# Edge counts by groups of 4 destinations, four chunks compared at once, 28 tiles by counts

**Profiler page.** How to read it: one execution, slowest core, us unless ns; L and a number is a source line. 1 busy time by engine, 2 the same in 40 slices (tenths; PEclk the granted TensorE clock), 3 DMA queues, 4 the chain that set the end, 5 groups by cost and what they waited for, 6 DMA issues and landing times.

```text
span 1684.2 us, 26071 instructions
## 1 busy us (share of the span) xinstructions
PE 1326.1 (79%) x7551; PEld 953.2 (57%) x7551; DVE 1221.7 (73%) x4846; ACT 450.3 (27%) x951; POOL 743.0 (44%) x731
## 2 busy tenths in 40 slices
PE   0366556787889999989899779960099999999996
PEld 0254223454556677767677668850056776677664
DVE  5995999998989999998987168881115654465436
ACT  1455201111222333323323245420032122212220
POOL 2546754777677777777777000006501211121012
PEclk9878898999989999999999888755599999999998
DMA  7256433444833333333333371015302022211200
GB/s 229 93 176 211 107 71 57 88 88 107 257 87 102 100 100 98 98 98 101 101 101 101 100 241 50 25 53 188 98 4 89 24 82 90 86 51 66 92 6 8
DMA packets 158508, 165.28 MB, mean 98 GB/s; under 512 B 76502, under 2 KB 134032, under 8 KB 157614
## 3 DMA queue, kind: packets, MB, share of 16 engines
q1 hardware_dynamic: 125982, 83.24, 16.6%
q0 software_dynamic: 30928, 79.61, 15.9%
q10 hardware_dynamic: 1472, 0.96, 0.3%
HBM read 118.09 MB, written 49.09 MB: 99 GB/s over the span
## 4 chain that ended last, share of the span: by engine, by line
PE 40%; DVE 23%; SPq 12%; POOL 11%; issue 9%; DMA 4%; ACT 1%; DVEq 0%; POOLq 0%; ACTq 0%
PE pH L942 13%; PE pR L955 12%; SPq L522 8%; DVE rows L1278 8%; POOL gath L724 8%; DVE rows L1276 5%; PE pR L893 2%; POOL slot_table L743 2%; PE pT L771 2%; PE pR L790 2%; PE pR L819 2%; PE pR L820 2%; SPq L518 1%; PE pG L910 1%; DMA res_table<-gath 1%
## 5 line engine op out<-in xcount | busy, mean ns | idle before, releaser
L724 POOL DMA_INDIRECT gath<-xn_table,stage x518 | 546.6, 1055 | 208.8 <-issue 151.1
L1278 DVE TENSOR_SCALAR rows<-key,stage 128x392 f16<-128x392 f16 x1508 | 500.3, 332 | 0.0
L1276 DVE TENSOR_SCALAR rows<-lane,stage 128x128 f16<-128x128 f16 x1508 | 370.5, 246 | 3.9 <-PE pT L804 2.6
L819 PE MATMUL pR<-res,rows 128*128 128x257 f16 x1176 | 266.8, 274 | 0.7 <-DVE sums L1327 0.7
L820 PE MATMUL pR<-res,rows 128*128 128x256 f16 x1176 | 266.4, 273 | 0.0
L757 POOL DMA_INDIRECT out_rows<-res,stage x64 | 70.6, 1103 | 398.5 <-DVE res L1519 338.2
L804 PE MATMUL pH<-rows 128*128 128x392 f16 x785 | 167.6, 348 | 75.9 <-DVE rows L1278 75.8
L1022 ACT ACTIVATE rows<-pH 128x392 f16<-128x392 f32 x190 | 92.3, 498 | 344.6 <-PE pH L804 344.2
L804 PE MATMUL pT<-rows 128*128 128x392 f16 x723 | 150.7, 338 | 37.6 <-DVE rows L1278 37.4
L804 PEld LDWEIGHTS pH<-rows 128*128 128x128 f16 x785 | 75.9, 102 | 137.5 <-DVE rows L1278 81.6
L743 POOL DMA_INDIRECT slot_table<-rows,slot_ix x49 | 49.0, 1000 | 234.3 <-DVEq L1481 219.7
(11 more groups left out here) (188 smaller groups left out, 1933.2 us busy)
## 6 DMA issues: line engine op xcount, KB each, us to landing
gath<-xn_table,stage POOLq DMA_INDIRECT x518
gath<-in_L_ffn_w SPq DMA_DIRECT2D x8, 1024.0 KB, 6.3
res<-in_L_ffn_w SPq DMA_DIRECT2D x8, 1024.0 KB, 7.5
slot_table<-fill SPq DMA_DIRECT2D x1, 7930.0 KB
stage<-slot_table SPq DMA_DIRECT2D x8, 910.0 KB
rows<-in_x SPq DMA_DIRECT2D x6, 1024.0 KB, 12.8
xn_table<-res SPq DMA_DIRECT2D x6, 1024.0 KB
rows_table<-rows SPq DMA_DIRECT2D x6, 1024.0 KB, 7.1
```

Source lines behind the costliest of these rows:

```text
L724: nc.gpsimd.indirect_dma_start(gath[:, (j % SLOTS) * COLS + k % COLS, 0:2 * D], None, xn_table, bass.IndirectOffsetOnAxis(ap=src_ix[:, k:k ...
L819: nc.tensor.matmul(pD[:, 0:CNT], of, pieces[:, h, D:D + CNT], start=first, stop=False)
L1276: nc.vector.tensor_scalar(hot[:, at + h, 0:P], lane16[:, :], lane_dup[:, b % 2, c + h:c + h + 1], None, ALU.is_equal)
L1278: done = nc.vector.tensor_scalar(hot[:, at + h, P:HOT], key16[:, :], key_dup[:, b % 2, c + h:c + h + 1], None, ALU.is_equal)
```

**Timings so far.**

| what | value |
|---|---|
| median of 3 runs | 1687.28 us (1681.61 to 1688.46) |
| the profiled execution | 1685.93 us, span 1684.2 us |
| TensorE busy | 1326.1 us (79%) |
| VectorE busy | 1221.7 us (73%) |
| GpSimd busy | 743.0 us (44%) |
| ScalarE busy | 450.3 us (27%) |
| mean granted TensorE clock | 0.911 |

**Reference program.**

```python
# x: (6250, 256) f32; src, dst: (200000,) int32; dst is sorted and crowds at low numbers (6250 * u**2)
msg_sum = segment_sum(x[src], dst, num_segments=n)
deg = segment_sum(ones, dst, num_segments=n)
agg = msg_sum / maximum(deg, 1.0)[:, None]
f = gelu(agg @ W_l.T + b_l + x @ W_r.T)
f = (f - mean(f)) * rsqrt(var(f) + 1e-5) * ln_gamma + ln_beta
# residuals, then layer norm, top-1 of 8 experts with capacity, 256 -> 1024 -> 256, residual
```

**Modification.** The first 28 tiles go by counts, and 21 by gathers. A group has 4 destinations, so a key has 196 values. Two groups share a PSUM bank side by side, and ScalarE copies them out in one instruction. One VectorE instruction compares four chunks; the lane and key values are stored four times each for that. The one-hots lie in a ring of 8 places of 4 chunks (3 places of 8 before). SyncE loads 32 groups a tile, with one semaphore a tile, where all tiles from the fourth on shared one. The starts of the groups are clamped before they go to DRAM, in two tables. A few buffers move.

```diff
-T = 24
-GD = 8
+T = 28
+GD = 4
 TG = P // GD
 GW = GD * NT
 NG = T * TG
-KEY_UNIT = 1.0 / GD
+PAIR = 2
+PG = TG // PAIR
+KEY_UNIT = 1.0 / 8
...
-BATCH = 8
-HOT_BATCHES = 3
+BATCH = 4
+HOT_BATCHES = 8
 HOT = P + GW
-PART = 8 * BATCH
+PART = 16 * BATCH
...
-    chunk, source, gathered, pace, lag = 0.20, 0.23, 0.24, 5.1, 2
+    chunk, source, gathered, pace, lag = 0.12, 0.23, 0.24, 6.0, 2
...
-            start = [sp.alloc_register(f"sp_start{q}") for q in range(TG)]
-
-            def count_codes(t, k):
-                sp.load(start, start_row[0:1, t * TG:(t + 1) * TG])
+            start = [sp.alloc_register(f"sp_start{q}") for q in range(16)]
+
+            def count_codes(t):
                 at = TILE_COL[t]
                 for q, c in enumerate(GROUP_CHUNKS[t]):
-                    first = sp.snap(start[q], min_val=0, max_val=E - P * c)
+                    if q % 16 == 0:
+                        sp.load(start, start_row[0:1, t * TG + q:t * TG + q + 16])
+                    first = sp.snap(start[q % 16], min_val=0, max_val=E - P * c)
                     sp.dma_start(codes[:, at:at + c], code_table[bass.ds(first, P * c)].rearrange("(p c) -> p c", p=P)
-                                 ).then_inc(codes_in[k], 16)
+                                 ).then_inc(codes_in[t], 16)
                     at += c
...
-                    g = t * TG + q
-                    first, last = CHUNK_GROUP[t].index(q) == c0 + c, c0 + c + 1 == CHUNK_GROUP[t].index(q) + GROUP_CHUNKS[t][q]
+                    g, half = t * PG + q // PAIR, q % PAIR
+                    start = CHUNK_GROUP[t].index(q)
+                    first, last = start == c0 + c, c0 + c + 1 == start + GROUP_CHUNKS[t][q]
                     slot = (s % HOT_BATCHES) * BATCH + c
-                    if first and g >= COUNT_BANKS:
+                    if first and half == 0 and g >= COUNT_BANKS:
                         pe.wait_ge(counts_taken, g - COUNT_BANKS + 1)
-                    done = nc.tensor.matmul(pC[g % COUNT_BANKS][:, 0:GW], hot[:, slot, 0:P], hot[:, slot, P:HOT],
-                                            start=first, stop=last)
-                    if last:
+                    done = nc.tensor.matmul(pC[g % COUNT_BANKS][:, half * GW:(half + 1) * GW], hot[:, slot, 0:P],
+                                            hot[:, slot, P:HOT], start=first, stop=last)
+                    if last and half == PAIR - 1:
...
-                    at = counts[:, t % 2, :, q * GD:(q + 1) * GD]
-                    of = pC[g % COUNT_BANKS][:, 0:GW].rearrange("p (h d) -> p h d", d=GD)
+                    at = counts[:, t % 2, :, q * PAIR * GD:(q + 1) * PAIR * GD].rearrange("p h (g d) -> p h g d", g=PAIR)
+                    of = pC[g % COUNT_BANKS][:, 0:PAIR * GW].rearrange("p (g h d) -> p h g d", g=PAIR, d=GD)
...
-                for h in range(n):
-                    nc.vector.tensor_scalar(hot[:, at + h, 0:P], lane16[:, :], lane_dup[:, b % 2, c + h:c + h + 1], None,
-                                            ALU.is_equal)
-                    done = nc.vector.tensor_scalar(hot[:, at + h, P:HOT], key16[:, :], key_dup[:, b % 2, c + h:c + h + 1],
-                                                   None, ALU.is_equal)
+                for v, like, of, w in ((hot[:, at:at + n, 0:P], lane16, lane_dup, P), (hot[:, at:at + n, P:HOT], key16, key_dup, GW)):
+                    done = nc.vector.tensor_tensor(
+                        v.rearrange("p n (a b) -> p n a b", b=4),
+                        like[:, :].rearrange("p (a b) -> p a b", b=4).unsqueeze(1).to_broadcast([P, n, w // 4, 4]),
+                        of[:, b % 2, c:c + n, :].unsqueeze(2).to_broadcast([P, n, w // 4, 4]), ALU.is_equal)
                 done.then_inc(hots_ready, 1)
```

More of the change, by code:

```diff
@@ L76 @@
 PATTERN_COL = [sum(sum(p) for p in PATTERNS[:k]) for k in range(len(PATTERNS) + 1)]
-LARGE = [q for q in range(TG) if GROUP_CHUNKS[0][q] * P > MOST]
+PAIR_CHUNKS = [[sum(c[q * PAIR:(q + 1) * PAIR]) for q in range(PG)] for c in GROUP_CHUNKS]
+LARGE = [q for q in range(PG) if max(GROUP_CHUNKS[0][q * PAIR:(q + 1) * PAIR]) * P > MOST]
 assert LARGE == list(range(len(LARGE))) and max(c for tile in GROUP_CHUNKS[1:] for c in tile) * P <= MOST
-BATCH = 8
-HOT_BATCHES = 3
+BATCH = 4
+HOT_BATCHES = 8
 HOT = P + GW
-PART = 8 * BATCH
+PART = 16 * BATCH
 COLS = 4
@@ L98 @@
 FB_P = ROW_EDGES // FB_COLS
-assert EDGE_ROWS * ROW_EDGES == E == EP * EN and EN % ROW_EDGES == 0 and NG % (32 * ROUNDS) == 0
+assert EDGE_ROWS * ROW_EDGES == E == EP * EN and EN % ROW_EDGES == 0 and NCAP <= (P - 1) * ROUNDS
 BATCHES = [(t, c0, min(BATCH, TILE_CHUNKS[t] - c0)) for t in range(T) for c0 in range(0, TILE_CHUNKS[t], BATCH)]
@@ L137 @@
 TILE_DONE = [BLOCK_STEP[(GATHER_COL[u + 1] - 1) // COLS] for u in range(NT - T)]
-LARGE_STEP = max(k for k, (t, c0, _) in enumerate(BATCHES) if t == 0 and c0 < sum(GROUP_CHUNKS[0][q] for q in LARGE))
+LARGE_STEP = max(k for k, (t, c0, _) in enumerate(BATCHES) if t == 0 and c0 < sum(PAIR_CHUNKS[0][q] for q in LARGE))
 OVER_STEP, OVER_PE_STEP, KEEP_STEP = LARGE_STEP + 3, LARGE_STEP + 4, LARGE_STEP + 6
@@ L154, in batch_end @@
     t, c0, n = BATCHES[k]
-    q = CHUNK_GROUP[t][c0 + n - 1]
-    return t * TG + q if c0 + n == TILE_CHUNKS[t] or CHUNK_GROUP[t][c0 + n] != q else None
+    q = CHUNK_GROUP[t][c0 + n - 1] // PAIR
+    return t * PG + q if c0 + n == TILE_CHUNKS[t] or CHUNK_GROUP[t][c0 + n] // PAIR != q else None
 def block_end(j):
@@ L256, in gnn_moe @@
         start_table = nc.dram_tensor("start_table", (ROUNDS * P,), I32).ap()
+        load_table = nc.dram_tensor("load_table", (ROUNDS * P,), I32).ap()
+        room_table = nc.dram_tensor("room_table", (ROUNDS * P,), F32).ap()
         range_table = nc.dram_tensor("range_table", (EDGE_ROWS, 2), I32).ap()
@@ L293, in gnn_moe @@
         o += GATHER_COLS
[L294 to L297, removed]
         bases = stage_flat[:, o:o + PATTERN_COL[-1] // 2 + 1].bitcast(F16)
         o += PATTERN_COL[-1] // 2 + 1
[L300 to L303, removed]
+        start_row = stage_flat[0:1, o:o + NCAP].bitcast(I32)
+        o += NCAP
         assert o <= 2 * G * ROW, o
+        o = NT * P + HOT_BATCHES * BATCH * HOT // 2
+        decoded = [rows_flat[:, o + k * PART:o + (k + 1) * PART] for k in range(3)]
+        o += 3 * PART
+        lane_dup, key_dup, rel_dup = (
+            rows_flat[:, a:a + 4 * n].bitcast(F16).rearrange("p (b n k) -> p b n k", b=2, k=4)
+            for a, n in ((o, PART), (o + 4 * PART, PART), (o + 8 * PART, max(GATHER_CHUNKS))))
+        assert o + 8 * PART + 4 * max(GATHER_CHUNKS) <= NT * ROW
         onehot = sb("onehot", [P, ONEHOTS, COLS, P], F16)
@@ L309, in gnn_moe @@
         thresholds = sb("thresholds", [P, ROUNDS])
-        row_found = sb("row_found", [P, 5, ROUNDS])
+        row_found = sb("row_found", [P, 6, ROUNDS])
         row_ix = sb("row_ix", [P, ROUNDS], I32)
-        starts = sb("starts", [P, ROUNDS], I32)
+        starts = sb("starts", [P, 2, ROUNDS], I32)
+        next_start = sb("next_start", [P, ROUNDS], I32)
+        room = sb("room", [P, ROUNDS])
         next_first = sb("next_first", [EP, 2], I32)
@@ L356, in gnn_moe @@
         logits = routing[:, 0:NT * X].rearrange("p (t e) -> p t e", e=X)
+        dst_ix = routing[:, 0:GATHER_COLS].bitcast(I32)
         small = routing[:, NT * X:].rearrange("p (k t) -> p k t", k=6)
-        start_row = routing[0:1, 0:ROUNDS * P].bitcast(I32)
-        assert ROUNDS * P <= NT * X + 6 * NT
         fill = sb("fill", [P, ROW])
@@ L369, in gnn_moe @@
         o += EDGE_ROWS + ROUNDS * ROW_EDGES
-        below = sums_flat[:, o:o + EDGE_ROWS]
-        o += EDGE_ROWS
+        below = sums_flat[:, o:o + max(EDGE_ROWS, ROUNDS * ROW_EDGES)]
+        o += max(EDGE_ROWS, ROUNDS * ROW_EDGES)
         w_r_sb = sums_flat[:, o:o + DK * D].rearrange("p (k d) -> p k d", k=DK)
@@ L376, in gnn_moe @@
         o += 2 * D
-        room_row = sums_flat[0:1, o:o + NCAP]
-        o += NCAP
+        room_row = sums_flat[0:1, o:o + ROUNDS * P]
+        o += ROUNDS * P
         assert o <= (NT + 1) * CNT, o
-        latest_row, found_row, gap_row = (bad[0:1, k * 512:k * 512 + NCAP + 1] for k in range(3))
         n8 = NT * X
@@ L421, in gnn_moe @@
                              "firsts_in", "rows_found", "row_edges_in"))
-        last_set, starts_found, starts_stored, starts_in, starts_ready, ranges_found, ranges_stored = (sem(s) for s in (
-            "last_set", "starts_found", "starts_stored", "starts_in", "starts_ready", "ranges_found", "ranges_stored"))
+        room_set, room_stored, room_in, last_set, starts_found, starts_stored, loads_stored, next_start_in, starts_ready, ranges_found, ranges_stored = (sem(s) for s in (
+            "room_set", "room_stored", "room_in", "last_set", "starts_found", "starts_stored", "loads_stored", "next_start_in", "starts_ready", "ranges_found", "ranges_stored"))
```

(105 more changed lines are left out.)

**Effect.** Change in run time: +22.4%.

The changed kernel takes 2068.42 us (median of 4 runs, 2054.71 to 2086.51) against 1687.72 us before (4 runs, 1681.61 to 1688.46). The ratio is 1.2238, with a 95% interval of 1.2145 to 1.2332: the kernel is 22% slower. One of the four runs of the changed kernel, 2086.51 us, fell in a slower state of the chip, and the ratio is taken without it. The forecast was 1,612 us, with 1,570 to 1,665 as its range, so it missed the direction as well as the size.

The account below looks back on a forecast made before the run. VectorE was to leave the path and TensorE to bound the counting stage: 215 us chunks, 295 pairs and 90 gathered chunks make 600, ending near 870 instead of 945; 75 us off gives 1,612 us, range 1,570 to 1,665.

Parts of the forecast that it names:

- under a tile's 23 us of work: SyncE's loads in the counting stage: 32 transfers take about 19 us a tile, still less than a tile's work.
- the sum: Counting stage's end, near 870 us: start about 180, 10 later, 600 TensorE, 20 VectorE's lead in tile 0, 50 stalls.
- SyncE's term: SyncE's load queue: 9.2 us for 16 transfers, so about 19 us for the 32 of a tile.
- The start: Counting stage: it starts perhaps 10 us later, since SyncE issues 32 transfers a tile.
- VectorE's comparisons of four chunks: Counting stage: 413 ns by 128 lanes, about 551 ns for 784 elements; all comparisons fall from 674 to about 422 us.
- VectorE left the path: Counting stage: VectorE needs some 540 us and leaves the path except in tile 0; TensorE takes over.
- The feared way to the slow side: TensorE's short products cost 0.166 us like long ones, stage 125 us longer, kernel about 1,730 us; chance of slower 0.07.
- The part after the stage: Everything behind the counting stage: untouched by the change.
- TensorE's share: Counting stage: about 215 us for 2,050 chunks at 0.09 to 0.12 each, within TensorE's 600 us against 612 before.

Follow-up runs that it names:

- the three experiments: Changed kernel with the general pass's loads moved early (1643.01 us), with the row of starts aligned (1950.68 us), and with both (1578.5 us).
- both edits: Changed kernel with the general pass's loads behind tile 6's codes and the row of starts at a multiple of 16 words: 1578.5 us, ratio 0.9339 to before.

**Why the prediction was wrong.**

**The main cause.** TensorE, VectorE, ScalarE and GpSimd stood still for 505 us, from 385 to about 890 us, waiting for three small loads of a general pass which SyncE issues only after all its other loads. The prediction did not look at that queue's tail. It followed what the change removes from VectorE and TensorE, and asked of SyncE's longer list of loads only whether it keeps up tile by tile. The proof is the run in which nothing but the place of these three loads in SyncE's order was changed, to behind the codes of tile 6: it took 1643.0 us instead of 2068.4, and the kernel went from 22% slower than before to 2.9% faster. The length of the queue sets the length of the stand-still: SyncE's last code load went out at 854 us instead of 417, since there were 896 instead of 384 and the register loads between them took longer; with the register loads fast again, and nothing else changed, it went out at 726 us, and the stand-still was 383 us. In the kernel before, the same loads were issued at 445 us and wanted at about 480, so the order did no harm and no wait pointed to it.

**The step that failed.** It was the statement that SyncE's 32 transfers a tile cost about 10 us at the start and then stay "under a tile's 23 us of work". A queue's load was compared with one consumer's rate only. The question left out was what else is in the queue, behind these loads, and at what step of the other engines it is wanted: at tile 6 of 28, with 21 tiles of loads ahead of it. The general pass and its wait are not in the sum at all, and the wait measured 505 us.

**The size of SyncE's term.** The prediction scaled 9.2 us for 16 loads to 19 us for 32. Measured were 23.3 us, because each register load of 16 starts took 3.27 us instead of 0.97. The row of starts had moved to an address that is no multiple of 16 words. Moved by three words, it took 0.98 us again, a tile's 32 loads took 18.9 us, which is what the scaling gave, and the time fell from 2068.4 to 1950.7 us with the stand-still still there (383 us). 3.27 us are 204 ns for each of the 16 registers, and 0.98 us are 61. The Trainium skill, Runtime: NRT & Kernel Launch, section Instruction fetch mechanics, gives about 200 ns a register, even in bulk, for the runtime's own register loads, which the page says come from HBM; it does not speak of a row in on-chip memory, as here. The trace shows 204 ns for the row that wasn't aligned, near that figure, and 61 for the aligned one, so here the cost goes by the address.

At 23.3 us a tile the supply was no longer faster than the work, which was itself quicker than the forecast 23 us: from tile 6 on the changed kernel did 22 tiles in 436 us (893 to 1329), 19.8 us each, with all their codes in place. So with the pass early but the slow register loads kept, VectorE waited 108.7 us for codes; with both mended the kernel took 1578.5 us, 6.6% under the kernel before, measured beside it. Even then the work came to 21.1 us a tile. Two of GpSimd's gathers took 12.5 and 11.9 us, and from 500 to 700 us the chain of waits ran through its gathers alone; that these two had put it behind is inferred, not tested.

**The start.** It came 26 us later (191 against 165 us), not 10. About 13 of these had built up by 61 us already: twice as many starts have to be found, in 8 rounds instead of 4 of a comparison and a sum of 2 us together, and in 8 gathers instead of 4. The slow register loads account for about 5: with the row aligned the stage began at 186 us. The rest was not followed up.

**What held.** VectorE's comparisons of four chunks took 421 and 562 ns, where 413 and 551 were forecast, and VectorE left the path, though later than in tile 0: from 200 to 300 us it was still busy for 98.8 us of 100. TensorE became the engine at its limit, at 99.8 to 100 us of 100. The feared way to the slow side, that a product of 196 columns costs as much as one of 392, did not come: the next product begins 0.34 us after the first of four, so each takes 85 ns, below the forecast 90 to 120; for 2,052 chunks that is about 175 us, where the sum had 215. The part after the stage was untouched, 729 us in both. These terms made up the forecast of 1,612 us, which lies between the two runs without the stand-still, 1643.0 and 1578.5 us; that it lies there is luck, since errors work against each other: the slow supply and the long gathers, which it did not have, and TensorE's share, which it put too high. The sum also has a slip: 180 + 10 + 600 + 20 + 50 us is 860, where it says 870. The outcome was decided by a wait that the sum did not have.

**What stays open.** That the general pass's place ahead of tile 6 is too early, rather than its loads too late, was not separated by a run; either would end the stand-still. The time by which loads slow down while other engines run (25 us over the stage) was seen in two runs, and its cause was not looked for. Nor was that of the two long gathers, which came in the three experiments and in neither of the two kernels themselves; they come at the same place in GpSimd's list each time (the 157th or 158th and the 164th or 165th of 422). And no run divides the 6.6% gain into the parts of the change: smaller groups, comparisons by four, four more tiles by counts.

**What to carry to other kernels.**

When a change multiplies the entries of an in-order queue, list what stands behind them in that queue, and for each item the step at which another engine wants it. An item with 30 us to spare shows no wait in the profile and stops everything once the queue grows. Short loads that other engines need early go ahead of bulk loads that are needed late.

Where a small table is moved to make room, look at the address it gets: here three words of padding were worth 64.5 us once the stand-still was gone.

**What the runs showed of the hardware.**

- A register load of 16 words from one partition took 974 to 978 ns (median) when the row began at a multiple of 16 words, and 3270 to 3272 ns when it began at word 2877; a load of one word from the same row took 277 ns. Only these rows were tried.
- While the four engines stood still the granted TensorE clock was 0.50 of full speed (1.2 GHz); it was 1.00 (2.4 GHz) from 900 us on, in the first whole window after work had begun again at 893.
- In each of the three experiments one indirect DMA of GpSimd took 12.5 us (12,508 ns with the early pass, 12,503 with both edits, 12,505 with the aligned row) and another, 21 us later, 11.7 to 11.9 us, where the longest one took 1.6 us in the kernel before and 3.4 in the changed one. With the aligned row alone SyncE issued nothing at that time.
- At a clock of 1.00, products of 196 columns followed each other in 85 ns, where eight of 392 columns took 1.33 us in the kernel before, 166 ns each.
